# A written-out first attention with the MoE routing split by chunks of tokens

## What was changed

TensorE, ScalarE and GpSimd get unrolled code for the whole first attention. The pieces of batch elements 2 to 7 are made one in each of iterations 1 to 18. For the three chunks that finish inside the attention, the output projection, the norm and the gate logits are put between units of iterations 12 to 14, 20 to 22 and 28 to 30, and each such chunk is then routed inside the attention too: picking the expert (VectorE, three iterations behind the projection), counting places (TensorE), the place (VectorE), slots and four indirect stores (GpSimd, six iterations behind). The fourth chunk is routed behind the attention, with its slots on GpSimd. The count of a chunk adds the masks of all earlier tiles by matmuls with ones. The diff below leaves out semaphore names.

```diff
...
@@ -228,6 +228,7 @@
         ps_logits = ps[:, 0, 0:CH * EXPERTS]
+        ps_places = ps[:, 0, CH * EXPERTS:2 * CH * EXPERTS]
@@ -264,13 +265,11 @@
         OUT_LAG = 4
-        OUT_AT = [(c + 1) * ITERS // CHUNKS + OUT_LAG for c in range(CHUNKS - 1)]
+        OUT_AT = {(c + 1) * ITERS // CHUNKS + OUT_LAG: c for c in range(CHUNKS - 1)}
         PIECES = [(b, a) for b in range(BATCH) for a in range(PARTS)]
-        PARTS_AT = {1 + n: PIECES[n + 2 * PARTS:n + 2 * PARTS + 1] for n in range(5)}
-        PARTS_AT.update({6 + n: PIECES[2 * n + 11:2 * n + 13] for n in range(5)})
-        PARTS_AT[11] = PIECES[21:]
-        FAR = OUT_AT[0]
+        PARTS_AT = {1 + n: piece for n, piece in enumerate(PIECES[2 * PARTS:])}
         SETUP = 9
+        ROUTE, SLOT = 8, 8
         NORMS = {"qkv0": 0, "gates": 1, "qkv1": 2, "mlp": 3}
@@ -427,7 +426,6 @@
                     pool.wait_ge(st_done[0], n - JH + 1)
-                pool.sem_inc(mask_go, 1)
                 for qt in range(KT):
@@ -465,6 +463,35 @@
+            def route_slots(c):
+                cs = slice(c * CH, (c + 1) * CH)
+                who, place, keep, slot, tmp = (rs[:, i, cs] for i in (1, 4, 5, 6, 7))
+                pool.wait_ge(rstep, ROUTE * (c + 1))
+                nc.gpsimd.tensor_scalar(keep, place, float(CAP), None, ALU.is_le).then_inc(slot_step, 1)
+                nc.gpsimd.tensor_scalar(tmp, who, -float(CAP), float(EXPERTS * CAP - 1), ALU.mult, ALU.add).then_inc(slot_step, 1)
+                pool.wait_ge(slot_step, SLOT * c + 2)
+                nc.gpsimd.tensor_tensor(slot, tmp, place, ALU.add).then_inc(slot_step, 1)
+                pool.wait_ge(slot_step, SLOT * c + 3)
+                nc.gpsimd.tensor_tensor(tmp, slot, spill[:, cs], ALU.subtract).then_inc(slot_step, 1)
+                pool.wait_ge(slot_step, SLOT * c + 4)
+                nc.gpsimd.tensor_tensor(tmp, tmp, keep, ALU.mult).then_inc(slot_step, 1)
+                nc.gpsimd.tensor_tensor(slot, slot, keep, ALU.mult).then_inc(slot_step, 1)
+                pool.wait_ge(slot_step, SLOT * c + 6)
+                nc.gpsimd.tensor_tensor(tmp, tmp, spill[:, cs], ALU.add).then_inc(slot_step, 1)
+                nc.gpsimd.tensor_copy(back_idx[:, cs], slot).then_inc(slot_step, 1)
+                pool.wait_ge(slot_step, SLOT * c + 7)
+                nc.gpsimd.tensor_copy(slot_idx[:, cs], tmp).then_inc(slots_ready, 1)
+            def scatter(c):
+                if c == 0:
+                    pool.wait_ge(zeroed, 16)
+                pool.wait_ge(slots_ready, c + 1)
+                for t in range(c * CH, (c + 1) * CH):
+                    pool.indirect_dma_start(dispatched[:, :], bass.IndirectOffsetOnAxis(slot_idx[:, t:t + 1], 0),
+                                            xn_all[:, t, :], None).then_inc(scattered, 16)
             def serve0():
@@ -477,24 +504,17 @@
-                for it in range(FAR):
+                for it in range(ITERS + 3):
+                    if it - 1 in OUT_AT:
+                        rstd(1, OUT_AT[it - 1])
                     step(it // 2, it % 2)
+                    if it - 6 in OUT_AT:
+                        route_slots(OUT_AT[it - 6])
+                        scatter(OUT_AT[it - 6])
                     if it < CHUNKS:
                         add_bias(0, it, bo_b[0])
-                    for b, a in PARTS_AT.get(it, ()):
-                        if a < PARTS - 1:
-                            leave(0, b, a)
-                for c in range(CHUNKS - 1):
-                    if c:
-                        with pool.Fori(OUT_AT[c - 1] // 2, OUT_AT[c] // 2) as h:
-                            step(h, 0)
-                            step(h, 1)
-                    rstd(1, c)
-                with pool.Fori(OUT_AT[-1] // 2, ITERS // 2) as h:
-                    step(h, 0)
-                    step(h, 1)
-                step(ITERS // 2, 0)
-                step(ITERS // 2, 1)
+                    if it in PARTS_AT and PARTS_AT[it][1] < PARTS - 1:
+                        leave(0, *PARTS_AT[it])
@@ -536,11 +556,8 @@
             rstd(1, CHUNKS - 1)
-            pool.wait_ge(zeroed, 16)
-            pool.wait_ge(slots_ready, 2)
-            for t in range(TILES):
-                pool.indirect_dma_start(dispatched[:, :], bass.IndirectOffsetOnAxis(slot_idx[:, t:t + 1], 0),
-                                        xn_all[:, t, :], None).then_inc(scattered, 16)
+            route_slots(CHUNKS - 1)
+            scatter(CHUNKS - 1)
             for r in range(RING):
...
@@ -662,7 +680,7 @@
                 def step(h, p):
-                    k, v = back(h, p, 1), back(h, p, LAG + 1)
+                    it, k, v = 2 * h + p, back(h, p, 1), back(h, p, LAG + 1)
                     for j in range(JH):
@@ -677,26 +695,16 @@
                             save_pkT(0, *k)
-                for it in range(FAR):
-                    step(it // 2, it % 2)
-                    for b, a in PARTS_AT.get(it, ()):
-                        part(0, b, a)
-                for c in range(CHUNKS - 1):
-                    if c:
-                        with act.Fori(OUT_AT[c - 1] // 2, OUT_AT[c] // 2) as h:
-                            step(h, 0)
-                            step(h, 1)
-                    if c:
-                        save_rowsT("gates", c - 1)
-                        save_logits(c - 1)
-                    save_rowsT("out0", c)
-                with act.Fori(OUT_AT[-1] // 2, ITERS // 2) as h:
-                    step(h, 0)
-                    step(h, 1)
-                save_rowsT("gates", CHUNKS - 2)
-                save_logits(CHUNKS - 2)
-                for it in range(ITERS, ITERS + 4):
+                        if j == 1 and it in PARTS_AT:
+                            part(0, *PARTS_AT[it])
+                        if j == 1 and it in OUT_AT:
+                            save_rowsT("out0", OUT_AT[it])
+                        if j == 1 and it - 2 in OUT_AT:
+                            save_rowsT("gates", OUT_AT[it - 2])
+                        if j == 3 and it - 2 in OUT_AT:
+                            save_logits(OUT_AT[it - 2])
+                for it in range(ITERS + 4):
                     step(it // 2, it % 2)
@@ -766,7 +774,7 @@
             save_logits(CHUNKS - 1)
-            act.wait_ge(rstep, 2)
+            act.wait_ge(rstep, ROUTE * (CHUNKS - 1) + 2)
             nc.scalar.activation(rt[:, 1], rt[:, 0], ACT.Exp).then_inc(gate_exp, 1)
@@ -867,15 +875,35 @@
-            def beside(use, c):
+            def turn_beside(use, c):
                     if c:
-                        pe.wait_ge(logits_saved, c)
+                        pe.wait_ge(rstep, ROUTE * c - 1)
                     pe.wait_ge(ctx_done[0], (c + 1) * ITERS // CHUNKS)
                 turn_rows(use, c)
+            def count_places(c):
+                pe.wait_ge(mask_done, c + 1)
+                pe.wait_ge(logits_saved, c + 1)
+                pe.wait_ge(setup_dve, SETUP + 1)
+                n = CH * EXPERTS
+                flat = mask_b[:].rearrange("p t e -> p (t e)")
+                nc.tensor.matmul(ps_places, triu_b[:], flat[:, c * n:(c + 1) * n], start=True, stop=False, skip_group_check=True)
+                for t in range(1, CH):
+                    mm = nc.tensor.matmul(ps_places[:, t * EXPERTS:n], ones_b[:], flat[:, c * n:(c + 1) * n - t * EXPERTS], start=False,
+                                          stop=(c == 0 and t == CH - 1), skip_group_check=True)
+                for t in range(c * CH):
+                    mm = nc.tensor.matmul(ps_places.rearrange("p (t e) -> p t e", e=EXPERTS), ones_b[:],
+                                          mask_b[:, t:t + 1, :].to_broadcast([P, CH, EXPERTS]), start=False,
+                                          stop=(t == c * CH - 1), skip_group_check=True)
+                mm.then_inc(cum_done, 1)
+            def beside(use, c):
+                turn_beside(use, c)
                 product(use, c)
@@ -1029,8 +1057,18 @@
                 def step(h, p):
-                    s, k, v, t = back(h, p, LAG), back(h, p, 1), back(h, p, LAG + 1), back(h, p, LAG + 2)
+                    it, s, k, v, t = 2 * h + p, back(h, p, LAG), back(h, p, 1), back(h, p, LAG + 1), back(h, p, LAG + 2)
                     for j in range(JH):
+                        if j == 0 and it in OUT_AT:
+                            turn_beside("out0", OUT_AT[it])
+                        if j == 2 and it in OUT_AT:
+                            product("out0", OUT_AT[it])
+                        if j == 0 and it - 2 in OUT_AT:
+                            turn_beside("gates", OUT_AT[it - 2])
+                        if j == 2 and it - 2 in OUT_AT:
+                            product("gates", OUT_AT[it - 2])
+                        if j == 2 and it - 4 in OUT_AT:
+                            count_places(OUT_AT[it - 4])
                         if live(h):
@@ -1049,21 +1087,10 @@
-                for it in range(FAR):
```

(129 more changed lines are left out.)

## The computation

```python
# attention, layer 0 (16 heads of 8)
scores = jnp.einsum('bhqd,bhkd->bhqk', Q, K) / math.sqrt(D)
thresh = jax.lax.top_k(scores, U)[0][..., -1:]          # U = 27
scores = jnp.where(scores < thresh, -jnp.inf, scores)
attn = jax.nn.softmax(scores, axis=-1)
...
# mixture of experts, layer 0 (E = 16, C = 160)
logits = tokens @ gate_w.T
probs = jax.nn.softmax(logits, axis=-1)
expert_idx = jnp.argmax(probs, axis=-1)
mask = jax.nn.one_hot(expert_idx, E, dtype=jnp.int32)
locations = jnp.cumsum(mask, axis=0) - 1
mask = mask * (locations < C)
...
x = x + _L0_attn_ref(_layernorm(x), ...)
x = x + _L0_ffn_ref(_layernorm(x), ...)
x = x + _L1_attn_ref(_layernorm(x), ...)                # plain softmax attention with rope
x = x + _L1_ffn_ref(_layernorm(x), ...)                 # 128 -> 512 -> 128, relu
```

## Where the time went without the edit

| what | value |
|---|---|
| time, median of 3 runs | 997.86 us (994.87 to 1001.28) |
| the profiled execution: own time, span | 1001.56 us, 999.7 us |
| TensorE (PE) busy | 731.6 us (73%) |
| VectorE (DVE) busy | 707.5 us (71%) |
| ScalarE (ACT) busy | 580.4 us (58%) |
| GpSimd (POOL) busy | 425.7 us (43%) |
| chain that ended last | VectorE 31%, TensorE 24%, issue 17%, DMA 9%, GpSimd 8% |

### Profiler output for the unedited kernel

The page is one execution under the profiler, slowest core; times in us unless marked ns, Lnnn a source line. Parts: engine busy times, 40 slices in busy tenths (PEclk is TensorE's granted clock), DMA queues, the critical chain, the costliest instruction groups (busy, mean ns, idle before and its releaser), DMA issues.

```text
span 999.7 us, 18984 instructions
## 1 busy us (share of the span) xinstructions
PE 731.6 (73%) x4912; PEld 419.4 (42%) x4912; DVE 707.5 (71%) x2378; ACT 580.4 (58%) x1693; POOL 425.7 (43%) x703
## 2 busy tenths in 40 slices
PE   6567867776687786877777777309737789989978
PEld 3233434333343343433434443209613445545546
DVE  6688897885999996999997994303556645555462
ACT  6567777766687874877775774002214456655521
POOL 4146446434545463454633636154176433341130
PEclk9777897778889976999996997559968899999999
DMA  2250100010000010010010110026211222222001
GB/s 78 72 171 16 34 27 26 13 35 18 13 29 24 14 38 12 14 40 15 21 42 10 34 42 24 22 66 185 70 37 44 77 82 70 72 74 72 17 1 43
DMA packets 46937, 44.77 MB, mean 45 GB/s; under 512 B 4748, under 2 KB 34444, under 8 KB 46872
## 3 DMA queue, kind: packets, MB, share of 16 engines
q1 hardware_dynamic: 44568, 37.74, 12.3%
q0 software_dynamic: 2304, 6.29, 2.3%
HBM read 33.01 MB, written 11.01 MB: 44 GB/s over the span
## 4 chain that ended last, share of the span: by engine, by line
DVE 31%; PE 24%; issue 17%; DMA 9%; POOL 8%; SPq 6%; ACT 6%; POOLq 0%; ACTq 0%; DVEq 0%
DVE rest L1273 6%; DMA ring<-parts_d 6%; DVE top L1254 5%; DVE top L1268 5%; DVE top L1261 4%; DVE top L1279 4%; SPq L331 4%; ACT sign L651 3%; PE ps L1017 2%; POOL drop L433 2%; PE ps L950 2%; PE ps L1151 2%; DMA parts_d<-hT 2%; PE ps L955 2%; PE ps L951 2%
## 5 line engine op out<-in xcount | busy, mean ns | idle before, releaser
L651 ACT ACTIVATE sign<-s_sb,top 128x256 bf16<-128x256 f32 x512 | 253.5, 496 | 72.1 <-DVE top L1254 70.3
L433 POOL TENSOR_SCALAR drop<-s_sb,thr 128x256 bf16<-128x256 f32 x256 | 230.5, 921 | 124.5 <-DVE thr L1328 124.5
L950 PE MATMUL ps<-sign,far_b 128*128 128x512 bf16 x256 | 109.1, 426 | 88.4 <-DVE top L1279 60.6
L982 PE MATMUL ps<-pkT,sel 128*128 128x512 bf16 x256 | 105.6, 412 | 30.7 <-ACT pt_sb L632 17.0
L1254 DVE MAX8 top<-s_sb 128x8 f32<-128x256 f32 x256 | 95.0, 411 | 38.9 <-ACT s_sb L661 38.9
L1336 DVE TENSOR_REDUCE row_max<-ps 128x4 f32<-128x1024 f32 x64 | 78.3, 1224 | 56.1 <-PE ps L970 54.2
L955 PE MATMUL ps<-ring 128*128 (+1 forms) x512 | 108.8, 298 | 0.0
L951 PE MATMUL ps<-ones_b,low_b 128*128 128x512 bf16 x256 | 108.5, 424 | 0.0
L985 PE MATMUL ps<-ring 128*128 (+1 forms) x512 | 107.4, 293 | 0.0
L1273 DVE MATCH_REPLACE8 rest<-top,ps 128x256 f32<-128x256 f32 x256 | 103.9, 411 | 0.0
L1268 DVE MAX8 top<-ps 128x8 f32<-128x256 f32 x256 | 95.8, 414 | 5.1 <-PE ps L955 5.0
(11 more groups left out here) (156 smaller groups left out, 1275.3 us busy)
## 6 DMA issues: line engine op xcount, KB each, us to landing
ring<-parts_d SPq DMA_DIRECT2D x192, 48.0 KB
ring<-parts_d SPq DMA_DIRECT2D x64, 144.0 KB
parts_d<-hT SPq DMA_DIRECT2D x96, 64.0 KB, 2.6
ring<-in_w SPq DMA_DIRECT2D x16, 256.0 KB, 2.9
ring<-in_w POOLq DMA_DIRECT2D x16, 256.0 KB, 4.5
dispatched<-zero_rows SPq DMA_DIRECT2D x1, 1280.0 KB, 7.6
xg<-dispatched SPq DMA_DIRECT2D x4, 320.0 KB, 5.4
expert_out<-y_sb SPq DMA_DIRECT2D x16, 80.0 KB, 2.4
```

The costliest lines, as they stand in the source:

```text
L433: ins = nc.gpsimd.tensor_scalar(drop[:, j, qt, :], s_sb[:, p, u, :], thr[:, p, u:u + 1], None, ALU.is_lt)
L651: ins = nc.scalar.activation(sign[:, r, j % 2, qt, :], s_sb[:, p, u, :], ACT.Sign, scale=-1.0, bias=top[:, p, u, 8 * r + 7:8 * r + 8], acc ...
L950: nc.tensor.matmul(out, far_b[:], sign[:, r, j % 2].rearrange("p q n -> p (q n)"), start=True, stop=False, skip_group_check=True)
```

## Timing with the edit

Faster: a run takes 6.6% less time than it did.

The changed kernel takes 934.8 us (median of 4 runs, 927.71 to 935.39) against 999.44 us, the kernel before over four runs (the 997.86 us above are three of them): the ratio is 0.9343, with a 95% interval of 0.9286 to 0.94. That is faster by 65 us, where 41 us were forecast.

The account below looks back on a forecast made before the run. The prediction took VectorE to bound the first attention, with a serial routing stretch behind it. Stores 15, handovers net 14 and pieces 12 us summed to 41 us, so about 957 us, range 941 to 974.

Parts of the forecast that it names:

- the pieces' term: Up to 220 us of the first attention: one Q or K piece per iteration, in its middle, returns 12 us.
- the term put at nothing: Behind the first attention: the last chunk's slots made on GpSimd instead of VectorE, in a chain about as long, count nothing.
- The bound: First attention: VectorE bounds it, busy 38.5 of 40 us in the undisturbed window from 300 to 340 us.
- The stores' term: Serial routing stretch behind the first attention: twelve of sixteen indirect stores leave it, 1.26 us each, 15 us.
- some two thirds of the loss: Up to 220 us: share of VectorE's early loss that one mid-iteration piece per iteration should return, 12 us.
- The term for the handovers: Inside the first attention: spreading projection, norm and gates returns about 20 us, less 6 us of routing work, net 14 us.
- new work on VectorE: Inside the first attention: nine small routing operations per chunk, at most about 0.25 us each, cost 6 us in all.
- The strongest way to the other side: First attention: written-out TensorE and ScalarE code loses 4.5 us per 40 us, 45 against 29 gained, about 1014 us; slower: 0.07.

## Review

### Why the direction was right and the size too small

The main cause of the 65 us is that VectorE, which bounds the first attention, hardly waits there any more: the stretch of its lists became 47.3 us shorter with the same 498 to 499 us of work, its idle time fell from 68.9 to 20.4 us. The larger part of that comes from the pieces of Q and K, whose place at the end of ScalarE's iteration held up GpSimd and, behind it, the masks: put back alone they cost 25 us. The other part of the 65, 24 us by the trace, is the shorter serial stretch behind the attention. With the pieces back at the end of eleven iterations, the gates and projections between iterations, and all stores at the end, the changed kernel went back to 995.5 us, a ratio of 0.9967 to the kernel before. Written-out code alone left the kernel before at 998 us.

The forecast was 41 us: 15 for the stores, 14 for the handovers, 12 for the pieces, and nothing for the rest of the serial stretch. The measured time lies below its range of 941 to 974 us. The steps that failed are the size of the pieces' term and the term put at nothing: the stretch of the lists gave 47.3 us, where 14 and 12 are 26, and the way from the lists to the stores 8.3.

1. The bound was right. The prediction read from an undisturbed window that VectorE could be busy 38.5 of 40 us; after the change the other windows came to 37.7 to 39.5.

2. The stores' term was right by the trace: twelve of sixteen indirect stores taken from the serial stretch at 1.26 us each, 15 us. The stretch from the first store to the experts became 15.6 us shorter. With only the stores put back the kernel was 8 to 10 us slower, and the way to the experts in its trace 15.8 us longer; runs don't separate 10 from 15.

3. The term for the pieces failed in size: 12 us forecast, 25 measured when only they were put back (16 to 34 by the intervals; the stretch of the lists in that trace is 29.9 us longer). The chain of waits was the one that the prediction named: GpSimd stood 78.1 us in front of subtractions for which ScalarE had not made the piece, and the masks behind them came late. But the prediction put it down to two and three pieces per iteration. Iterations 1 to 5 make only one each, and GpSimd waited 36.2 of the 78.1 us there; where two subtractions fell into one iteration, the second waited 0.74 us. What these waits have in common is that the piece stood at the end of ScalarE's iteration; in the changed kernel it stands in the middle, and GpSimd waited for it only once, 4.3 us at the start. The forecast had some two thirds of the loss come back, which was a guess; nearly all did: up to 222 us 4.9 of 19.4 us of waiting for score copies remained, and 0.2 of 7.0 us for rebuilt scores, a wait that the sum left out. And the loss didn't end at 220 us: with the pieces put back VectorE waited 7.3 us for score copies from 222 to 262 us, against 0.9 in the changed kernel. In the kernel before, the three pieces of the eleventh iteration also stood ahead of ScalarE's copy for the first handover, where VectorE waited 7.7 us, and 4.3 and 2.8 in two kernels with such a handover but without the pieces there.

4. The term for the handovers came out near the trace, but not by its steps. It was 20 us back, less 6 us of new work on VectorE, net 14. With the whole handover put back VectorE waited 20.6 us at the three handovers, as forecast, but 5.8 us less elsewhere, so the stretch of the lists was 13.2 us longer. That kernel was 21 us slower (14 to 27 by the intervals); the other 7.0 us of its trace lie behind the lists, where slots and stores of the second chunk held GpSimd for 7.3 us ahead of the last masks. That 13.2 and 14 agree is luck in part, for the new work was sized too high: nine operations in each of three chunks, at most 0.25 us each (that would be 6.75 us; the sum had 6). They take 0.18 to 0.22 us each by record, but between two independent lists most of that overlaps: the seven for picking the expert advance the chain of waits by 0.88 us per chunk, and VectorE's busy time in the stretch rose by 1.3 us in all. The chain in the changed kernel shows two of them inside the attention first (start, us, what), then behind it:

```profile
541.66 0.09 DVE rt L1471
541.75 0.67 DVE top L1278 x2
542.42 0.12 DVE rt L1473
```

```profile
588.22 0.21 DVE rt L1471
588.45 0.24 DVE rt L1473
588.71 0.23 DVE rs L1475
```

The same lines advance the chain by 0.09 and 0.12 us inside, and by 0.21 and 0.24 us behind, where each waits for the one before. The Trainium skill, page "VectorE: DVE Perf Modes", section "The TRN2 errata — SBUF-src ops pay a fixed extra latency per instruction", says that a fixed cost stands between instructions and that many small tiles each pay it. The trace agrees for the dependent chain: there an operation over four times the elements took 0.43 us in the kernel before and one over a chunk 0.23 now, so some 0.16 us of the 0.23 are fixed (an estimate from these two). Where the neighbours are independent, the whole advance of 0.09 to 0.12 us is less than that.

5. The way from the last list to the first store gave 8.3 us by the trace (39.6 instead of 47.9); the prediction looked only at the last chunk's slots, as long on GpSimd as before on VectorE (2.9 and 3.1 us to the first store), and put the whole at nothing. Up to the last projection it became 4.9 us shorter; the third chunk's gates, which stood there from 599.5 to 601.9 us in the kernel before, are 2.4 of these. From that projection to the first routing operation it became 0.9 us shorter; its eight matmuls took 2.09 us at a granted TensorE clock of 0.50 before (628.5 to 630.7 us) and 1.17 at 1.00 after (577.9 to 579.1). The routing became 2.5 us shorter, 5.7 us from its first operation to the first store instead of 8.2, since it picks and counts one chunk and not four. With everything else put back and only the routing by chunk kept, the way from list to store was still 3.2 us shorter than before. The gates belong to the handover; why the clock differed is not shown. In the first fence below, the kernel before; in the second, the changed one.

```profile
628.52 2.09 PE ps L862 x8
```

```profile
577.89 1.17 PE ps L870 x8
```

6. The strongest way to the other side, that written-out code of TensorE and ScalarE causes the early loss and would carry it over the whole attention, was refuted: with the hardware loops of the kernel before written out and nothing else changed, the ratio was 1.0008 (0.9972 to 1.0044).

7. A handover's cost was not its own work alone. Put back without the gates, the projections made VectorE wait 4.3, 3.8 and 2.8 us, and the stretch of the lists was 8.9 us longer; with the previous chunk's gates ahead of them in the same gap the second and third wait were 7.8 and 6.5 us, and the stretch was 13.2 us longer, with the norms' 3.5 us in either case. TensorE's clock has a share that no run separates: at the first handover, which has no gates ahead, these two kernels waited 4.3 us with the projection at a granted clock of 0.50 (eight matmuls 2.08 us) and 2.8 us with it at 1.00 (1.16 us).

Singly, pieces (25), whole handover (21) and stores (8 to 10) make 54 to 56 us; together they make 62. With 6 to 9 us open in each, that gap is not clear of noise. In the stretch of the lists the traces have 29.9 us for the pieces and 13.2 for the handover, and 46.4 for both with the stores; one place where they meet is the first handover, where VectorE waited 2.8 us with the handover put back alone and 8.4 with everything put back.

### What to carry to other kernels

Where one engine bounds a pipelined stage, sum its idle time over the stage and ask for each wait whether anything would still cause it after the change; a flat discount such as two thirds halved a term here without evidence. Look at the engines off the bound for a side job that waits on a third engine in the middle of an in-order queue: here small subtractions, held up by 78 us in all, delayed the masks behind them. Ask of such a job where in the iteration its input is made, before counting how many there are. A few small independent instructions put between larger ones on the bounding engine cost less here than their recorded durations, so read their price from how far the chain advances. And when a part is put back to price it, check in which stretch of the trace the time returns: a third of the handover's 21 us came back behind the stage that it was meant to price.

### What was not expected of the hardware

Writing out the code of three engines for 20 more iterations (the instruction queues moved 0.93 MB instead of 0.73) changed no time that could be measured: 998.35 against 997.32 us, a ratio of 1.0008 (0.9972 to 1.0044). And four indirect stores on GpSimd inside the attention, 331.5 to 336.6 us, put off the next masks (they start at 336.6 us, right behind, without waiting for their threshold) without a wait on VectorE worth the name: 1.8 us for score copies between 320 and 375 us.
